# Routing of a mixture of experts moved into the state-space phase before it

### What does this kernel compute?

```python
def _selective_scan(u, A_log, D, x_proj_w, dt_proj_w, dt_proj_b):
    A = -jnp.exp(A_log)
    x_dbl = u @ x_proj_w.T
    dt, Bm, Cm = jnp.split(x_dbl, [DT_RANK, DT_RANK + D_STATE], axis=-1)
    delta = jax.nn.softplus(dt @ dt_proj_w.T + dt_proj_b)
    dA = jnp.exp(delta[..., None] * A)
    dBu = delta[..., None] * Bm[:, :, None, :] * u[..., None]

    def step(h, inp):
        dA_t, dBu_t, C_t = inp
        h = dA_t * h + dBu_t
        y = jnp.einsum('bdn,bn->bd', h, C_t)
        return (h, y)
...
def _moe(x, gate_w, w1, w2):
    gates = jax.nn.softmax(x @ gate_w.T, axis=-1)
    vals, idx = jax.lax.top_k(gates, K)
    vals = vals / jnp.sum(vals, axis=-1, keepdims=True)
    sparse = jnp.sum(jax.nn.one_hot(idx, E, dtype=x.dtype) * vals[..., None], axis=-2)
    h = jax.nn.gelu(jnp.einsum('bld,ehd->bleh', x, w1), approximate=False)
    y = jnp.einsum('bleh,edh->bled', h, w2)
    return jnp.einsum('bled,ble->bld', y, sparse)
skip = x
xn = _rmsnorm(x)
xm = _mamba(xn, in_proj_w, conv_w, conv_b, x_proj_w, dt_proj_w, dt_proj_b, A_log, D, out_proj_w) + xn
xm = _rmsnorm(xm)
return _moe(xm, gate_w, w1, w2) + skip
```

### What was edited?

The class `Routed`, so far used by the last mixture alone, is split into two arrays of rows, `first` (all 32 tiles) and `second` (a ring, here of 8 tiles). The state-space phase writes its rows to `first`, and takes the logits of batch t-2 inside batch t. In batches 6, 10 and 14 VectorE picks the experts of eight tiles (a lump) and TensorE ranks them, with the running count of the tiles before; GpSimd sends these rows in the batches behind. The last lump is routed at the end of the phase and its 16 sends are issued by `sparse`. The batches are written out, where seven turns of a loop of two batches were run before. ScalarE's decays of the second half are all placed ahead of the next batch's front. GpSimd waits for the blanks of the sorted array, `filled`, before its loop over the batches. In the diff below the other uses of `Routed`, which follow its new names, are left out.

```diff
+class Routed:
+
+    def __init__(self, sc, ring=NT):
+        self.ring = ring
+        self.first = sc.sb("first", [P, NT, C + 2])
+        self.second = sc.sb("second", [P, ring, C + 2])
+        self.map_row = sc.sb("map_row", [P, CAP // 128 + 8], I32)
+        self.map_own = sc.sb("map_own", [P, CAP // 128 + 8], I32)
+        self.idx = sc.sb("idx", [P, 2, NT], U32)
+        self.sent = sc.sem("sent")
+        self.map_ready = sc.sem("map_ready")
+    def send(self, nc, xs, i):
+        for k, row in enumerate((self.first[:, i, :], self.second[:, i % self.ring, :])):
+            nc.gpsimd.indirect_dma_start(xs, bass.IndirectOffsetOnAxis(self.idx[:, k, i:i + 1], 0), row, None).then_inc(self.sent, 16)
+
+def mamba(nc, xres, rt, ident, dram, mtag, store):
...
-            for j in turns(eng, NB // 2, last=1):
+            for j in turns(eng, NB // 2, last=7):
...
+        def routed(t):
+            return (t - 6) // 4 if isinstance(t, int) and t in (6, 10, 14) else None
...
+            exact = dict(allow_small_or_imprecise_dtypes=True)
+            pool.iota(col[:], pattern=[[0, T], [1, E]], base=0, channel_multiplier=0, **exact).then_inc(S["consts"], 1)
+            pool.iota(first12[:, :, C], pattern=[[1, NT]], base=0, channel_multiplier=NT, **exact).then_inc(S["consts"], 1)
+            pool.iota(turn_w[:], pattern=[[0, E], [XW, CAP // XW]], base=0, channel_multiplier=0, **exact).then_inc(S["consts"], 1)
+            pool.iota(tile_no[:], pattern=[[1, J], [0, E]], base=0, channel_multiplier=0, **exact).then_inc(S["consts"], 1)
+            pool.memset(ones[:], 1.0).then_inc(S["consts"], 1)
+            pool.memset(run[:], 0.0).then_inc(S["consts"], 1)
+            pool.memset(before[:], 0.0).then_inc(S["consts"], 1)
+            pool.wait_ge(S["consts"], 7)
+            pool.affine_select(out=before[:], in_=before[:], compare_op=ALU.is_ge, fill=1.0, base=0,
+                               pattern=[[-1, P]], channel_multiplier=1).then_inc(S["consts"], 1)
+            pool.wait_ge(S["consts"], 8)
+            pool.wait_ge(filled, 32 * BLANKS)
+            def sets(lump, lo, hi):
+                pool.wait_ge(S["doubled"], 2 * lump + 2)
+                pool.wait_ge(S["shared"], 2 * lump + 2)
+                pool.wait_ge(S["slotted"], lump + 1)
+                for i in range(lump * T + lo, lump * T + hi):
+                    rt.send(nc, xs, i)
             for t, s, more in batches(pool):
                 st.begin(t)
+                lot, k = ((t - 7) // 4, (t - 7) % 4) if t >= 7 else (None, 0)
                 if more:
                     front(t + 1)
+                if lot is not None and k < 3:
+                    sets(lot, 3 * k, 3 * k + 2)
+                if more:
                     split(t + 1, 1 - s)
                     lost_part(t + 1)
                 if not (isinstance(t, int) and t == 0):
                     root_out(t - 1)
+                if lot is not None and k < 2:
+                    sets(lot, 3 * k + 2, 3 * k + 3)
             root_out(NB - 1)
+            sets(LUMPS - 2, 3, T)
...
+            def rows_in(t):
+                ac.wait_ge(S["rturned"], t + 1)
+                wait(ac, S["logits"], t)
+                nc.scalar.activation(rowT[:], rturnP, ACT.Copy).then_inc(S["rowT_ready"], 1)
+            def gates_in(t):
+                ac.wait_ge(S["logits"], t + 1)
+                nc.scalar.activation(rows(lgs, t), gateP, ACT.Copy).then_inc(S["lgs_ready"], 1)
+            def shares(lump):
+                mine = first12[:, lump * T:lump * T + T, :]
+                wait(ac, rt.sent, 16 * 2 * T * lump)
+                nc.scalar.activation(second[:, :, 0:C], mine[..., 0:C], ACT.Copy).then_inc(S["doubled"], 1)
+                nc.scalar.activation(second[:, :, C], mine[..., C], ACT.Copy, bias=float(CAP)).then_inc(S["doubled"], 1)
+                ac.wait_ge(S["split"], lump + 1)
+                for k in range(2):
+                    nc.scalar.activation(first12[:, lump * T:lump * T + T, C + 1] if k == 0 else second[:, :, C + 1], apart[:], ACT.Sigmoid, scale=1.0 - 2.0 * k
+                                         ).then_inc(S["shared"], 1)
...
                 if more:
                     norm_in(t + 1)
+                    decays(t, 1, 0, 4)
                     unit(t + 1, 1 - s)
-                    decays(t, 1, 0, 2)
+                    decays(t, 1, 4, 6)
                     turn_in(t + 1)
-                    decays(t, 1, 2, 13)
-                    front(t + 1, 1 - s, None if isinstance(t, int) and t == 0 else t - 1)
+                    decays(t, 1, 6, NS)
+                    front(t + 1, 1 - s, None if t == 0 else t - 1)
+                    if t >= 2:
+                        rows_in(t - 2)
                     soft(t + 1)
-                    decays(t, 1, 13, NS)
+                    if t >= 2:
+                        gates_in(t - 2)
                     logarithm(t + 1)
+                    if routed(t) is not None:
+                        shares(routed(t))
                 else:
                     decays(t, 1, 0, NS)
                     size_out(t - 1)
-            store(NB - 2)
-            size_out(NB - 1)
-            store(NB - 1)
+                    rows_in(t - 2)
+                    gates_in(t - 2)
+            for t in (NB - 2, NB - 1):
+                if t == NB - 1:
+                    size_out(t)
+                store(t)
+                rows_in(t)
+                gates_in(t)
+            shares(LUMPS - 1)
...
-            def front_out(t, s):
+            def front_out(t, s, turned):
                 pe.wait_ge(S["u_ready"], t + 1)
                 for w, m, j in ((xp_dt, 8, 1), (xp_bc, 32, 0)):
                     for c in range(2):
                         ins = nc.tensor.matmul(dblP[0:m, j, :], w[:, c, :], u[s][:, c, :], start=(c == 0), stop=(c == 1))
                 ins.then_inc(S["dbl_ready"], 1)
+                if turned is not None:
+                    turn_rows(turned)
                 pe.wait_ge(S["dt_copied"], t + 1)
                 pe.wait_ge(S["bc_copied"], t + 1)
                 for c in range(2):
                     ins = nc.tensor.matmul(xmP[:, c, :], dtw[:, c * P:(c + 1) * P], dtT[:], start=True, stop=True)
                 ins.then_inc(S["pre_ready"], 1)
+                if turned is not None:
+                    gates(turned)
...
+            def turn_rows(t):
+                pe.wait_ge(S["x2_ready"], t + 1)
+                if t < NB - 2:
+                    pe.wait_ge(S["oss_ready"], t + 2)
+                wait(pe, S["lgs_ready"], t)
+                for g in range(TB):
+                    ins = nc.tensor.transpose(rturnP[:, g * P:(g + 1) * P], row(first12, t, g)[:, 0:C], ident[:])
+                ins.then_inc(S["rturned"], 1)
+            def gates(t):
+                pe.wait_ge(S["rowT_ready"], t + 1)
+                for g in range(TB):
+                    ins = nc.tensor.matmul(gateP[:, g, :], rowT[:, g * P:(g + 1) * P], wr[:], start=True, stop=True)
+                ins.then_inc(S["logits"], 1)
+            def ranks(lump):
+                pe.wait_ge(S["chosen"], lump + 1)
+                pe.wait_ge(S["lgs_ready"], 4 * lump + 4)
+                pe.wait_ge(S["x2_ready"], min(4 * lump + 5, NB))
+                wait(pe, S["run_ready"], lump)
+                nc.tensor.matmul(rankP, before[:], both[:], start=True, stop=False, skip_group_check=True)
+                for g in range(1, T):
+                    nc.tensor.matmul(rankP[:, g:T, :], ones[:], both[:, 0:T - g, :], start=False, stop=False, skip_group_check=True)
+                nc.tensor.matmul(rankP, ones[:], run[:].unsqueeze(1).to_broadcast([P, T, E]), start=False, stop=True,
+                                 skip_group_check=True).then_inc(S["ranked"], 1)
             def carry(t, s):
                 wait(pe, S["x2_ready"], t)
+                wait(pe, S["lgs_ready"], t if t == NB - 1 else t - 1)
+                if routed(t + 1) is not None:
+                    pe.wait_ge(S["slotted"], routed(t + 1) + 1)
...
             for t, s, more in batches(pe):
                 first = isinstance(t, int) and t == 0
+                if routed(t) is not None:
+                    ranks(routed(t))
                 if not first:
                     carry(t - 1, 1 - s)
...
+            turn_rows(NB - 2)
+            gates(NB - 2)
             carry(NB - 1, 1)
             out(NB - 1)
+            turn_rows(NB - 1)
+            gates(NB - 1)
+            ranks(LUMPS - 1)
+            pe.wait_ge(S["run_ready"], LUMPS)
+            nc.tensor.matmul(gateP[:, 0, :], ones[:], run[:], start=True, stop=True).then_inc(S["counted"], 1)
...
+            def choose(lump):
+                ve.wait_ge(S["lgs_ready"], 4 * lump + 4)
+                if lump == 0:
+                    ve.wait_ge(S["consts"], 8)
+                wide = [P, T, E]
+                mine = lgs[:, lump * T:lump * T + T, :]
+                left = mine
+                for k in range(2):
```

(121 more changed lines are left out.)

19 lines of the change are left out of this document (11 added, 8 removed).

### What did one profiled run look like?

How to read it: one execution, slowest core, us unless ns; L and a number is a source line. 1 busy time by engine, 2 the same in 40 slices (tenths; PEclk the granted TensorE clock), 3 DMA queues, 4 the chain that set the end, 5 groups by cost and what they waited for, 6 DMA issues and landing times. The chain is left out here.

```text
span 3240.0 us, 52244 instructions
## 1 busy us (share of the span) xinstructions
PE 2509.7 (77%) x16200; PEld 1839.5 (57%) x16201; DVE 2211.5 (68%) x4511; ACT 1536.3 (47%) x4290; POOL 899.5 (28%) x1265
## 2 busy tenths in 40 slices
PE   3888787774197899998962498899999769978485
PEld 2566565553196566665641376566666546656374
DVE  4999999993023577776767634688887469877344
ACT  4666666651022577774532133577776334444111
POOL 4334443432554100002320311111110123224553
PEclk8888888885598799999985579899999979999598
DMA  9300000000275000000000030000000000000256
GB/s 352 134 1 0 0 0 0 0 1 14 90 226 166 11 1 0 0 1 7 0 7 0 11 54 16 1 1 0 0 0 1 8 16 0 0 8 19 87 168 184
DMA packets 97669, 128.30 MB, mean 40 GB/s; under 512 B 30393, under 2 KB 70145, under 8 KB 93442
## 3 DMA queue, kind: packets, MB, share of 16 engines
q1 hardware_dynamic: 88322, 107.66, 10.8%
q0 software_dynamic: 9216, 19.02, 1.7%
HBM read 69.23 MB, written 57.41 MB: 39 GB/s over the span
## 5 line engine op out<-in xcount | busy, mean ns | idle before, releaser
L677 DVE TENSOR_TENSOR_SCAN s_state<-s_decay,s_state 128x4096 f32<-128x4096 f32 x32 | 278.0, 8687 | 33.7 <-ACT s_decay L475 33.7
L573 PE MATMUL s_ysumP<-s_state,ident 128*128 128x256 f32 x1024 | 288.8, 435 | 1.6 <-DVE s_state L687 1.6
L1499 ACT ACTIVATE s5a_prob<-s5a_scoreP,s5a_nmax 128x256 f32<-128x256 f32 x512 | 235.2, 474 | 67.2 <-DVE s5a_nmax L1673 66.9
L573 PEld LDWEIGHTS s_ysumP<-s_state,ident 128*128 128x128 f32 x1024 | 219.1, 225 | 35.7 <-DVE s_state L687 1.9
L518 PE MATMUL s_bcP<-s_bc,s_sel 96*128 96x256 bf16 x768 | 151.6, 338 | 103.9 <-DVE s_state L687 90.1
L1499 ACT ACTIVATE s2s_prob<-s2s_scoreP,s2s_nmax 128x128 f32<-128x128 f32 (+1 forms) x512 | 208.2, 423 | 45.6 <-DVE s2s_nmax L1671 44.5
L475 ACT ACTIVATE s_decay<-s_delta,s_aneg 128x255 f32<-128x255 f32 x512 | 210.0, 493 | 33.1 <-DVE s_delta L654 32.9
L3161 POOL DMA_INDIRECT parts<-m_y,m_to x160 | 153.1, 957 | 163.8 <-DVE m_y L3252 129.5
L1673 DVE TENSOR_REDUCE s5a_nmax<-s5a_scoreP 128x4 f32<-128x1024 f32 x128 | 156.6, 1223 | 44.3 <-PE s5a_scoreP L1594 41.7
L518 PEld LDWEIGHTS s_bcP<-s_bc,s_sel 96*128 96x128 bf16 x768 | 82.5, 117 | 173.0 <-DVE s_state L687 122.5
L1671 DVE TENSOR_REDUCE s2s_nmax<-s2s_scoreP 128x2 f32<-128x256 f32 (+1 forms) x256 | 130.5, 551 | 64.9 <-PE s2s_scoreP L1589 60.7
(11 more groups left out here) (643 smaller groups left out, 6251.2 us busy)
## 6 DMA issues: line engine op xcount, KB each, us to landing
sorted<-blank SPq DMA_DIRECT2D x32, 1105.0 KB, 28.1
m_w<-in_m_w SPq DMA_DIRECT2D x120, 256.0 KB
m_xin<-sorted SPq DMA_DIRECT2D x80, 130.0 KB
m_w<-in_m_w SPq DMA_DIRECT2D x40, 128.0 KB
m_row<-parts SPq DMA_DIRECT2D x16, 256.0 KB, 5.3
s_mats<-s_scratch SPq DMA_DIRECT2D x4, 1024.0 KB, 12.4
m6r_row<-parts SPq DMA_DIRECT2D x16, 256.0 KB, 5.2
parts<-m_y,m_to POOLq DMA_INDIRECT x160
```

Source lines behind the costliest of these rows:

```text
L573: ins = nc.tensor.matmul(ysumP[:, c, :], ident[:], state[s][:, c, n, :], start=(n == 0), stop=(n == NS - 1))
L677: nc.vector.tensor_tensor_scan(cells, flat(decay[c]), cells, 0.0, ALU.mult, ALU.add).then_inc(S["scanned"], 1)
L1499: ins = nc.scalar.activation(prob[i][:, h, a:b], scoreP[i][:, h, a:b], ACT.Exp, bias=nmax[:, p % 4, h, r:r + 1], accum_out=den[s][:, r, 2 ...
```

### What were the times without the change?

| | |
|---|---|
| median of 3 runs | 3229.53 us |
| the profiled execution | 3241.83 us |
| its span | 3240.0 us |
| PE busy | 2509.7 us (77%) |
| DVE busy | 2211.5 us (68%) |
| ACT busy | 1536.3 us (47%) |
| POOL busy | 899.5 us (28%) |
| granted TensorE clock, mean | 0.87 of full speed |

### Faster or slower?

The kernel now needs 1.6% less time.

The changed kernel takes 3178.05 us (median of 4, 3175.42 to 3184.85) where the kernel before takes 3233.04 us (median of 4): ratio 0.9838, 95% interval [0.9815, 0.9861], 55 us less.

What follows compares the result with a forecast made beforehand. The prediction took VectorE to bound the state-space phase, with a serial tail of routing and sends behind it. Its terms, -88 - 32 + 18 + 45 = -57 us, gave 3172 us, range 3142 to 3200.

Steps and rivals of the forecast that it cites:

- the serial stretch between the phase and the experts: From the phase's last row to the first expert tile: 134.6 us shrinks to 47 us, 88 us saved.
- The decays: In the state-space phase: all decays before the front's work free most of VectorE's 33.7 us wait ahead of scans, 32 saved.
- The wait for the blanks: At the phase's start: GpSimd waits for all blank-filling transfers before batch 1's norm; first scan near 111 us, 45 us lost.
- PE's later carry and GpSimd's sends fit in their idle time: In the phase: TensorE's later carry and GpSimd's sends of routed rows were to fit in those engines' idle time.
- 6 us for a lump: Between the inputs: some 19 small VectorE instructions and a wait for TensorE, estimated 6 us each, 18 us for three lumps.
- The way to a slower time: In the phase: 48 sends each held behind a scan, delta up to 9 us late in nine batches; some 3250 us with the fill's wait.

### Why the prediction came out near, and which step missed

The forecast was 3172 us (3142 to 3200); the kernel takes 3178.05 us, 55 us less than before.

**The main cause of the gain: the routing and 38 of its 64 sends left the serial stretch between the phase and the experts.** From the last row of the phase to the first expert tile it was 134.6 us and is 42.7: 91.9 us saved, forecast 88. The order was as foreseen: ten sends of the third lump, their landing, ScalarE's copy into the ring, the phase's end, sixteen sends. The last lump's choice and ranks ran beside the ten sends. The 4 us beyond the forecast lie at the end: from the start of the last send to the first tile it took 5.1 us where 8.3 had been carried over, and sixteen sends have only fifteen intervals between their starts. Two timed kernels bear on the size. With the decays moved and the batches written out but no routing, 43.6 us were gained; with the routing and a late wait for the blanks as well, 111.6 us. The 68 us between them are the routing and the new array for the experts' results, told of below; the traces make that 91.9 - 27 + 6 = 71. It is a rough check, as the four times of the first kernel lie 34 us apart.

**The decays.** Forecast: most of the 33.7 us that VectorE waited ahead of its scans would be freed, 32 us. In the changed kernel that wait is 0.0, and 14 batches of 40.25 us in place of 42.56 make 32.3 us. (The batch of 42.1 us that was read is the shorter of two kinds that alternate, 42.05 and 43.28 us.) It was not a sure thing: with the decays moved alone the kernel gained 20 us, and VectorE waited 13.6 us for spreads (the matmuls that bring it B and C) instead, behind a convolution that took 5.1 to 6.8 us (mean clock 0.68 in one of them) where 3.72 us is its time at full clock. With the batches written out as well the phase was 34.1 us shorter. What separates the two is the clock under the convolution: in the trace of the first, batches with one of 3.72 us took 40.1 to 40.3 us and the others 41.0 to 42.8. Why the half level falls there in one kernel and not in the other wasn't settled, so that this term came out whole is in part luck.

**The wait for the blanks.** Forecast: GpSimd waits for all the blanks before it takes batch 1's norm, and the first scan starts near 111 us, 45 us late. It started at 110.27 us, 45.7 us late; two small errors met in this, as GpSimd went on at 107.99 us and not at 111, and the scan came 2.3 us behind it. But the loss was 55.1 us at batch 1's delta: the front of batch 1 used to run under the two scans of batch 0 and now followed the wait, so VectorE stood 11.35 us for spreads queued behind it, where it had stood 1.89 us for decays. With the wait put ahead of the first send instead, the kernel took 3118.01 us, 60 us less. This term was 10 us too small.

**The step that failed: "PE's later carry and GpSimd's sends fit in their idle time", and 6 us for a lump.** A lump costs 9 us (batches of 49.00, 49.35 and 49.48 us against 40.25), 27 us in all in place of 18. VectorE's own work is 3.1 us of choice and 1.2 us of slots. The other 4.6 us it stands idle for TensorE, 3.69 for the ranks and 0.87 for a spread: the ranks stand behind the sums of the batch before, the carry (the first addition to the output of the batch before, which frees the normed rows' buffer) behind the slots, the front behind the carry, and the spreads that VectorE needs between its scans behind the front. The convolution then fell at a mean clock of 0.69 and took 5.37 us for 3.72. When the slots were put behind 4 us more of VectorE's work, they were taken at the same moment of the batch, the front came no earlier and no later, the wait of 3.7 us at the ranks turned into 4.86 us at the spreads, and the batch stayed at 49.4 us. Part of the loss goes with the clock: in the kernel with the late wait for the blanks one batch with a lump found TensorE at full clock for the sums ahead of the ranks (eight in 1.89 us, not 3.07) and took 46.98 us. Of the sends the sentence was right: they stood in GpSimd's idle time and no delta came late.

**The sum.** Measured terms: -91.9 - 32.3 + 27 + 55.1 = -42 us, against a timed -55. About 6 us more come from a part that the prediction didn't name: the experts' results are fetched into an array of their own, with which alone the kernel before took 3223.25 us (3229.6). Some 7 us are left over, and no run shows their cause. Between the start of the attention and the end the traces of three kernels whose code is the same there needed 2158.9, 2163.4 and 2169.9 us, so a leftover of this size is within what one execution differs from the next. The total came nearer than its terms, and that is luck: two costs were too small by 9 and 10 us, and a tail better by 4 us, the array's 6 and the uncounted 7 gave as much back.

**The way to a slower time** was that sends would be held up behind scans, 48 of them in nine batches. Only 38 fell in the phase, in seven batches. None ran beside a scan, so it was never put to the test; but it was near, as in several batches the last of four sends ended 0.2 to 0.5 us before the next scan began.

### What carries over to other kernels?

A wait put ahead of a loop because something later needs it holds everything behind it in that engine's stream: here one for a send 350 us away cost 60 us, half of what the change gains without it. Put it at its first user. When work is slipped into a pipelined loop, follow the in-order stream of each engine that it touches, not the busy time; if moving the instruction that waits leaves the period as it was, the chain runs through another engine. And take differences between two single traces far from the change with a second trace at hand: 25 us in the second mixture stood in one execution of the kernel before and in no other trace.

### What did the runs show of the hardware?

GpSimd's arithmetic on SBUF stood still beside VectorE's scan. The timeline of the changed kernel has an addition of one element for the whole length of a scan (0.18 us at other times), and one of 128 x 512 elements at 1.27 us, as long as with VectorE idle (1.26 us at 51.33), beside VectorE's multiplication that reads its second input from PSUM:

```profile
110.26 8.68 POOL L89 TENSOR_TENSOR s_cell<-s_cell 1x1 f32<-1x1 f32 x1
```

```profile
735.60 1.27 POOL L429 TENSOR_TENSOR s_pos<-s_pos,s_lost 128x512 f32<-128x512 f32 x1
```

The Trainium skill, page SBUF — State Buffer, section Who interferes with whom, says that the port pair which the two engines share is an exclusive lock, and that a VectorE instruction with two SBUF inputs contends with a GpSimd instruction that reads SBUF; the trace agrees (8.68 us for one element beside the scan, whose two inputs are in SBUF; 1.27 us beside the multiplication, which has one there). The Trainium skill has in the same section, as an inference, that descriptor generation needs the write interface of that pair and such a VectorE instruction only the read one; no run here shows it, as no send met a scan.

TensorE's clock fell from full to half at about 45 us, ahead of the wait for the blanks, and stayed there through it. Granted clock of the changed kernel in four stretches (columns as above):

```profile
45.00:46.00 1.00, 0.04 (x1) 0.00 (x0) 0.00 (x0) 0.92 (x3) 0.84 (x4) 0.80 0.92 380
46.00:48.00 2.00, 1.34 (x7) 0.97 (x8) 0.00 (x0) 1.97 (x4) 0.78 (x2) 0.50 0.99 407
57.00:107.00 50.00, 1.70 (x8) 0.58 (x5) 7.37 (x12) 2.90 (x8) 0.00 (x0) 0.50 1.01 416
107.00:134.00 27.00, 12.41 (x55) 8.65 (x56) 12.72 (x6) 13.77 (x33) 13.45 (x14) 0.68 0.01 3
```

TensorE was busy for 1.70 us of the 50, and the late front then began at the half level, its convolution in 5.16 us. That is no cost of the wait: the same convolution took 5.47 us in the kernel before. The Trainium skill, page TensorE: Matmul & The Clock Gate, section What's actually happening, says that the clock is set by how busy TensorE has lately been and has two levels only; the trace agrees (0.50 in the idle stretch, 1.00 under the convolutions of 3.72 us). Not expected was that the same batch takes 40.2 or 41.4 us by where in it the half level falls: in the kernel with the decays moved alone 40.1 to 40.3 us with the convolution at 3.72 us, and 41.0 to 42.8 us with it at 5.1 to 6.8.
